# Silu of the first MLP as one ScalarE function, without the VectorE pass, with a new order of steps

## What was changed

For passes 1 and 2 ScalarE writes the Silu of the first product itself. The VectorE instruction at L1117, its semaphore `s1_done` and the factor 0.5 on the gain go; the first product's bank is released by ScalarE's reading instead. The list of steps is another one as well, from its first line to its last; shown are the lines of pass 1. In a step's name `up1.3` is tile 3 of pass 1, `s22.0` state step 22, channel half 0, on whose turn ScalarE makes the exponential of the next state; `cb` is the product with the gates, `x` what is made ahead of a pass, `z`, `p`, `i` and `c` what prepares the scans.

```diff
-   c3.0 i3.1 s10.0 s10.1 p2.0 s11.0 s11.1 c3.1 s12.0 s12.1 p3.0 s13.0 s13.1 s14.0 s14.1 s15.0 s15.1 gate0.0
-   gate0.1 gate0.2 gate0.3 lead1 s16.0 x1.0 s16.1 x1.1 s17.0 s17.1 s18.0 x1.2 x1.3
-up1.0 tanh1.0 mul1.0 x1.4 s18.1 s19.0 cb1.0
-up1.1 tanh1.1 s19.1 z1.0 z1.1 down1.0 z1.2 mul1.1 cb1.1
-up1.2 s20.0 s20.1 unpack0 tanh1.2 s21.0 s21.1 down1.1 mul1.2 cb1.2
-up1.3 tanh1.3 s22.0 down1.2 s22.1 mul1.3 cb1.3
-up1.4 s23.0 tanh1.4 s23.1 s24.0 mul1.4 cb1.4 s24.1 s25.0
-up1.5 tanh1.5 s25.1 s26.0 s26.1 p2.1 down1.3 mul1.5 cb1.5 down1.4 deq0
-up1.6 tanh1.6 s27.0 s27.1 mul1.6 cb1.6
-up1.7 tanh1.7 s28.0 s28.1 mul1.7 cb1.7 z1.3 down1.5 unpack1 p2.2
...
+   c3.0 i3.1 s10.0 s10.1 p2.0 s11.0 s11.1 c3.1 s12.0 s12.1 p3.0 s13.0 s13.1 s14.0 s14.1 lead1 s15.0 s15.1
+   gate0.0 gate0.1 gate0.2 gate0.3 s16.0 x1.0 s16.1 x1.1 s17.0 x1.2 s17.1 s18.0 x1.3
+up1.0 tanh1.0 x1.4 s18.1 s19.0 unpack0 s19.1 mul1.0 cb1.0
+up1.1 z1.0 tanh1.1 down1.0 z1.1 mul1.1 cb1.1
+up1.2 tanh1.2 s20.0 s20.1 z1.2 mul1.2 cb1.2
+up1.3 s21.0 s21.1 tanh1.3 s22.0 s22.1 down1.1 s23.0 mul1.3 s23.1 cb1.3
+up1.4 s24.0 s24.1 down1.2 tanh1.4 s25.0 down1.3 mul1.4 cb1.4
+up1.5 tanh1.5 s25.1 s26.0 mul1.5 cb1.5 down1.4 deq0
+up1.6 tanh1.6 s26.1 s27.0 down1.5 s27.1 mul1.6 p2.1 cb1.6 z1.3
+up1.7 unpack1 tanh1.7 s28.0 s28.1 p2.2 mul1.7 cb1.7
...
@@ up
-                    h1, h3 = (s1_done, fi + 1), (s2_done, (k - 1) * GT + t + 1) if t < GT else (act0_ready, fi + 1)
+                    h1, h3 = (th_ready, fi + 1), (s2_done, (k - 1) * GT + t + 1) if t < GT else (act0_ready, fi + 1)
@@ tanh
-                    nc.scalar.activation(thf[0:rows, :], up1[0:rows, :], ACT.Tanh, scale=0.5).then_inc(th_ready, 1)
+                    nc.scalar.activation(thf[0:rows, :], up1[0:rows, :], ACT.Silu).then_inc(th_ready, 1)
@@ vector
-            link(nc.vector.tensor_scalar(tg[:, 2:3], tg[:, 2:3], 0.5, None, ALU.mult))
@@ mul
-                up1, up3 = PB[bank_of[fi, "h1"]], PB[bank_of[fi, "h3"]]
+                up3 = PB[bank_of[fi, "h3"]]
                 dve.wait_ge(th_ready, fi + 1)
                 if k <= 2:
-
-                    nc.vector.scalar_tensor_tensor(thf[0:r, :], thf[0:r, :], 1.0, up1[0:r, :],
-                                                   ALU.add, ALU.mult).then_inc(s1_done, 1)
                     dve.wait_ge(h3_ready, fi + 1)
-                    dve.wait_ge(s1_done, fi + 1)
```

More of the change, by code:

```diff
@@ L129 @@
 ORDER = """
-i0.0 i0.1 c0.0 c0.1 i1.0 i1.1 p0.0 z0.0 z0.1 z0.2 z0.3 c1.0 c1.1 p0.1 p0.2 lead0 p1.0 s0.0 s0.1 s1.0 p1.1 s1.1
-   s2.0 p1.2 s2.1 s3.0 s3.1 s4.0 i2.0 s4.1 s5.0 s5.1 c2.0 i2.1 s6.0 s6.1 s7.0 s7.1 c2.1 i3.0 s8.0 s8.1 s9.0 s9.1
-   c3.0 i3.1 s10.0 s10.1 p2.0 s11.0 s11.1 c3.1 s12.0 s12.1 p3.0 s13.0 s13.1 s14.0 s14.1 s15.0 s15.1 gate0.0
-   gate0.1 gate0.2 gate0.3 lead1 s16.0 x1.0 s16.1 x1.1 s17.0 s17.1 s18.0 x1.2 x1.3
-up1.0 tanh1.0 mul1.0 x1.4 s18.1 s19.0 cb1.0
-up1.1 tanh1.1 s19.1 z1.0 z1.1 down1.0 z1.2 mul1.1 cb1.1
@@ L136 @@
-up1.2 s20.0 s20.1 unpack0 tanh1.2 s21.0 s21.1 down1.1 mul1.2 cb1.2
-up1.3 tanh1.3 s22.0 down1.2 s22.1 mul1.3 cb1.3
-up1.4 s23.0 tanh1.4 s23.1 s24.0 mul1.4 cb1.4 s24.1 s25.0
-up1.5 tanh1.5 s25.1 s26.0 s26.1 p2.1 down1.3 mul1.5 cb1.5 down1.4 deq0
-up1.6 tanh1.6 s27.0 s27.1 mul1.6 cb1.6
-up1.7 tanh1.7 s28.0 s28.1 mul1.7 cb1.7 z1.3 down1.5 unpack1 p2.2
-up1.8 s29.0 tanh1.8 s29.1 s30.0 mul1.8 cb1.8 down1.6 down1.7 deq1
-up1.9 tanh1.9 down1.8 s30.1 mul1.9 cb1.9 s31.0
-up1.10 s31.1 gate1.0 lead2 s32.0 down1.9 s32.1 tanh1.10 s33.0 gate1.1 mul1.10 cb1.10 s33.1 gate1.2 gate1.3
@@ L145 @@
[L145 to L174, removed]
+i0.0 i0.1 c0.0 c0.1 i1.0 i1.1 z0.0 z0.1 p0.0 z0.2 z0.3 c1.0 c1.1 p0.1 p0.2 lead0 i2.0 p1.0 s0.0 s0.1 s1.0 p1.1
+   s1.1 s2.0 p1.2 s2.1 s3.0 s3.1 s4.0 s4.1 s5.0 s5.1 c2.0 s6.0 i2.1 s6.1 s7.0 s7.1 c2.1 s8.0 i3.0 s8.1 s9.0 s9.1
+   c3.0 i3.1 s10.0 s10.1 p2.0 s11.0 s11.1 c3.1 s12.0 s12.1 p3.0 s13.0 s13.1 s14.0 s14.1 lead1 s15.0 s15.1
+   gate0.0 gate0.1 gate0.2 gate0.3 s16.0 x1.0 s16.1 x1.1 s17.0 x1.2 s17.1 s18.0 x1.3
@@ new lines @@
+up1.9 tanh1.9 s30.1 mul1.9 cb1.9 lead2
+up1.10 tanh1.10 down1.8 s31.0 s31.1 gate1.0 s32.0 s32.1 s33.0 down1.9 gate1.1 mul1.10 cb1.10 gate1.2
+up1.11 gate1.3 down1.10 tanh1.11 mul1.11 s33.1 x2.0 s34.0 s34.1 x2.1
+up1.12 tanh1.12 s35.0 s35.1 s36.0 s36.1 s37.0 x2.2 down1.11 s37.1 mul1.12 x2.3
+up2.0 tanh2.0 x2.4 mul2.0 cb2.0 down1.12 post1.0 s38.0 post1.1
+up2.1 unpack2 s38.1 tanh2.1 s39.0 mul2.1 cb2.1 s39.1
+up2.2 tanh2.2 s40.0 mul2.2 cb2.2 down2.0 down2.1 deq2
+up2.3 tanh2.3 mul2.3 cb2.3
+up2.4 tanh2.4 s40.1 unpack4 z2.0 z2.1 down2.2 down2.3 s41.0 z2.2 mul2.4 deq4 cb2.4
@@ new lines @@
+up2.5 tanh2.5 p3.1 mul2.5 cb2.5 s41.1 s42.0 s42.1
+up2.6 tanh2.6 unpack3 s43.0 mul2.6 cb2.6 down2.4 down2.5 deq3
+up2.7 down2.6 tanh2.7 s43.1 s44.0 p3.2 z2.3 mul2.7 cb2.7 s44.1 s45.0
+up2.8 s45.1 tanh2.8 s46.0 s46.1 lead3 mul2.8 cb2.8
+up2.9 tanh2.9 s47.0 s47.1 mul2.9 cb2.9 down2.7 down2.8 gate2.0 s48.0
+up2.10 tanh2.10 gate2.1 s48.1 s49.0 down2.9 mul2.10 gate2.2 cb2.10
+up2.11 gate2.3 tanh2.11 s49.1 x3.0 down2.10 s50.0 mul2.11 s50.1 x3.1 unpack8 split26
+up2.12 tanh2.12 s51.0 mul2.12 s51.1 s52.0 s52.1 s53.0 split27 s53.1 s54.0
@@ new lines @@
+up3.0 down2.11 down2.12 deq8 tanh3.0 mul3.0 post2.0 post2.1 split28
+up3.1 tanh3.1 unpack5 s54.1 down3.0 mul3.1 deq5 split29
+up3.2 tanh3.2 s55.0 down3.1 down3.2 mul3.2 unpack9 s55.1 split30
+up3.3 deq9 tanh3.3 mul3.3 split31
+up3.4 tanh3.4 s56.0 mul3.4 split32 s56.1
+up3.5 z3.0 down3.3 down3.4 unpack6 z3.1 tanh3.5 z3.2 mul3.5 deq6 split33
+up3.6 tanh3.6 s57.0 s57.1 s58.0 s58.1 unpack10 mul3.6 split34
+up3.7 down3.5 down3.6 deq10 tanh3.7 mul3.7 split35 z3.3
+up3.8 tanh3.8 unpack7 s59.0 down3.7 mul3.8 deq7 split36 down3.8
@@ L175 @@
+up3.9 tanh3.9 s59.1 mul3.9 split37 s60.0
+up3.10 s60.1 tanh3.10 down3.9 unpack11 s61.0 mul3.10 deq11 split38
+up3.11 tanh3.11 mul3.11 split39 s61.1 s62.0 s62.1 down3.10 down3.11 s63.0 s63.1
+up3.12 gate3.0 tanh3.12 mul3.12 split40 gate3.1
+up3.13 tanh3.13 mul3.13 split41 gate3.2
+up3.14 tanh3.14 mul3.14 gate3.3 down3.12 down3.13 split42 down3.14 x4.0 x4.1
 up3.15 tanh3.15 mul3.15 split43
 up4.0 tanh4.0 mul4.0 down3.15 post3.0 post3.1 split44 dsplit4.0
-up4.1 tanh4.1 down4.0 mul4.1 split45 dsplit4.1
@@ L178 @@
[L178 to L188, removed]
@@ L189 @@
-up4.13 down4.12 tanh4.13 mul4.13 split57 dsplit4.13
-up4.14 tanh4.14 mul4.14 dsplit4.14 down4.13
-up4.15 tanh4.15 mul4.15 dsplit4.15 down4.14 down4.15 post4.0 post4.1
+up4.1 tanh4.1 mul4.1 split45 dsplit4.1 down4.0
+up4.2 tanh4.2 mul4.2 split46 down4.1 dsplit4.2
+up4.3 tanh4.3 mul4.3 down4.2 split47 dsplit4.3
+up4.4 tanh4.4 mul4.4 split48 dsplit4.4 down4.3
+up4.5 tanh4.5 mul4.5 split49 down4.4 dsplit4.5
+up4.6 down4.5 tanh4.6 mul4.6 split50 dsplit4.6
+up4.7 tanh4.7 down4.6 mul4.7 split51 dsplit4.7
@@ L192 @@
+up4.8 down4.7 tanh4.8 mul4.8 split52 dsplit4.8
+up4.9 tanh4.9 mul4.9 split53 dsplit4.9 down4.8
+up4.10 down4.9 tanh4.10 mul4.10 split54 dsplit4.10
+up4.11 tanh4.11 down4.10 mul4.11 split55 dsplit4.11
+up4.12 tanh4.12 mul4.12 split56 dsplit4.12 down4.11
+up4.13 tanh4.13 mul4.13 split57 down4.12 dsplit4.13
+up4.14 tanh4.14 mul4.14 down4.13 dsplit4.14
+up4.15 tanh4.15 down4.14 mul4.15 down4.15 dsplit4.15 post4.0 post4.1
 """
@@ L371, in flamingo_kernel @@
             g_ready gT_ready xg_done xnT_ready xT_ready xl_ready whi_ready wlo_ready vhi_ready vlo_ready ahi_ready alo_ready logit_ready er_ready c_ready cP_ready cT_ready
-            h1_ready h3_ready th_ready s1_done s2_done act0_ready act1_ready dn_first dn_done oT_ready oTT_ready
+            h1_ready h3_ready th_ready s2_done act0_ready act1_ready dn_first dn_done oT_ready oTT_ready
             xo_done pb_ready deq_done tg_ready A_ready dve_chain""".split()
@@ L378, in flamingo_kernel @@
          g_ready, gT_ready, xg_done, xnT_ready, xT_ready, xl_ready, whi_ready, wlo_ready, vhi_ready, vlo_ready, ahi_ready, alo_ready, logit_ready, er_ready, c_ready, cP_ready, cT_ready,
-         h1_ready, h3_ready, th_ready, s1_done, s2_done, act0_ready, act1_ready, dn_first, dn_done, oT_ready, oTT_ready,
+         h1_ready, h3_ready, th_ready, s2_done, act0_ready, act1_ready, dn_first, dn_done, oT_ready, oTT_ready,
          xo_done, pb_ready, deq_done, tg_ready, A_ready, dve_chain) = [S[n] for n in names]
```

## What the kernel has to compute

```python
# first MLP, for all tokens
shared = silu(x @ ws1.T) * (x @ ws3.T) @ ws2.T
h1 = einsum('th,efh->etf', x, we1)
h3 = einsum('th,efh->etf', x, we3)
act = silu(h1) * h3
routed = einsum('etf,ehf,te->th', act, we2, c)     # c: the gates of the two best experts
# scan of a state-space layer, 16 states per channel
state = state * exp(d * A) + (d * u) * b
y = sum over the states of state * c
# the whole
x = x + tanh(g_xattn[0]) * scan0(ctx, layernorm(x))
x = x + tanh(g_ffn[0]) * moe(layernorm(x))
x = x + tanh(g_xattn[1]) * scan1(ctx, layernorm(x))
x = x + tanh(g_ffn[1]) * mlp4bit(layernorm(x))
```

## The kernel as it stood

| what | value |
|---|---|
| median of three runs | 512.38 us (510.67 to 513.64) |
| time of the profiled execution | 513.7 us |
| span of its core | 511.6 us |
| TensorE busy | 469.7 us, 92% |
| VectorE busy | 397.8 us, 78% |
| GpSimd busy | 310.9 us, 61% |
| ScalarE busy | 274.6 us, 54% |

### One profiled run, no edit

How to read it: one execution, slowest core, us unless ns; L and a number is a source line. 1 busy time by engine, 2 the same in 40 slices (tenths; PEclk the granted TensorE clock), 3 DMA queues, 4 the chain that set the end, 5 groups by cost and what they waited for, 6 DMA issues and landing times. The chain is left out here.

```text
span 511.6 us, 4912 instructions
## 1 busy us (share of the span) xinstructions
PE 469.7 (92%) x1360; PEld 248.4 (49%) x1360; DVE 397.8 (78%) x503; ACT 274.6 (54%) x435; POOL 310.9 (61%) x267
## 2 busy tenths in 40 slices
PE   3997998299999998999999998999999999999995
PEld 1332442164443443444444444355666566788883
DVE  2499999778997998998989997987898952444442
ACT  2884885243434624443262374477998734555541
POOL 0168998547985666654656875844687662455540
PEclk9979999859998999999999999999999999999998
DMA  7257758214462445224545522233344100100001
GB/s 208 71 167 254 237 177 231 78 63 125 149 190 69 141 106 167 76 69 118 160 130 154 177 86 82 83 97 90 104 135 121 53 0 0 43 0 0 1 0 41
DMA packets 34298, 54.41 MB, mean 106 GB/s; under 512 B 5528, under 2 KB 11336, under 8 KB 34272
## 3 DMA queue, kind: packets, MB, share of 16 engines
q1 hardware_dynamic: 34272, 54.12, 35.6%
HBM read 52.75 MB, written 1.34 MB: 106 GB/s over the span
## 5 line engine op out<-in xcount | busy, mean ns | idle before, releaser
L908 POOL TENSOR_TENSOR hC<-hs,Cs 128x512 f32<-128x512 f32 x128 | 197.8, 1560 | 71.4 <-DVE hs L1028 34.4
L1028 DVE TENSOR_TENSOR_SCAN hs<-dA,dBu 128x512 f32<-128x512 f32 x128 | 151.6, 1213 | 6.4 <-ACT dA L755 0.4
L755 ACT ACTIVATE dA<-delta,nA 128x510 f32<-128x510 f32 x128 | 87.1, 687 | 95.9 <-DVE hs L1028 95.3
L567 PE MATMUL Y<-hC,id_sb 128*128 128x512 f32 x256 | 120.7, 600 | 5.3 <-POOL hC L908 5.2
L649 PE MATMUL PB<-xT,wr 128*128 128x512 f32 x384 | 98.6, 405 | 2.2 <-DVE xT L1072 1.0
L645 PE MATMUL PB<-early,w_sb 128*128 128x512 f32 (+1 forms) x208 | 96.8, 610 | 3.5 <-DVE xT L1072 1.9
L1021 DVE TENSOR_TENSOR dBu<-du,Bs 128x1024 f32<-128x1024 f32 x64 | 90.0, 1407 | 1.7 <-DMA Bs<-rows 1.5
L649 PEld LDWEIGHTS PB<-xT,wr 128*128 128x128 f32 x384 | 71.5, 188 | 24.8 <-issue 7.3
L679 PE MATMUL DN<-act_t,w_sb 128*128 128x512 f32 (+1 forms) x168 | 79.9, 606 | 1.0 <-issue 1.0
L567 PEld LDWEIGHTS Y<-hC,id_sb 128*128 128x128 f32 x256 | 47.9, 191 | 66.8 <-issue 50.6
L645 PEld LDWEIGHTS PB<-early,w_sb 128*128 128x128 f32 (+1 forms) x208 | 39.1, 190 | 55.1 <-issue 49.4
(11 more groups left out here) (119 smaller groups left out, 426.3 us busy)
## 6 DMA issues: line engine op xcount, KB each, us to landing
Bs<-rows SPq DMA_DIRECT2D x64, 256.0 KB, 4.0
Cs<-rows SPq DMA_DIRECT2D x64, 256.0 KB, 4.1
cbs<-rows SPq DMA_DIRECT2D x8, 256.0 KB, 3.5
w_sb<-in_w1T SPq DMA_DIRECT2D x4, 396.0 KB, 5.7
w_sb<-in_w3T SPq DMA_DIRECT2D x4, 396.0 KB, 4.4
w_sb<-in_w2T SPq DMA_DIRECT2D x6, 256.0 KB, 4.5
x_sb<-in_x SPq DMA_DIRECT2D x1, 1024.0 KB, 7.8
pk<-in_pkG SPq DMA_DIRECT2D x4, 256.0 KB, 2.7
```

What stands on the lines that cost most here:

```text
L567: nc.tensor.matmul(Y[j][:, :], id_sb[:, :], hC[:, j, s % RC, :], start=False, stop=(n == DS - 1)).then_inc(y_done[j], 1)
L755: nc.scalar.activation(dA[j][:, :].rearrange("p (b l) -> p b l", b=HB)[:, :, 1:L], delta[:, ph % 2, j, :].rearrange("p (b l) -> p b l", b= ...
L908: nc.gpsimd.tensor_tensor(hC[:, j, s % RC, :], hs[:, s % RH, j, :], Cs[:, s % RBC, :], ALU.mult).then_inc(hc_ready, 1)
L1028: nc.vector.tensor_tensor_scan(hs[:, s % RH, j, :], dA[j][:, :], dBu[:, s % RU, j, :], 0.0, ALU.mult, ALU.add).then_inc(h_ready, 1)
```

## On the chip

The edit cost 0.73% of the run time.

The kernel became slower. Measured beside each other, 11 runs each, it takes 516.58 us (513.48 to 518.33) against 512.86 us of the kernel before; the ratio is 1.0073 with a 95% interval of 1.0053 to 1.0093, or 3.7 us. The profiled execution after took 517.62 us, with a span of 515.8 us.

What follows compares the result with a forecast made beforehand. The prediction took TensorE to bound the stretch from 102 to 339 us; 512.4 us minus 3.5 us of recovered TensorE idle time, with the table loads mostly hidden, gave about 509 us, between 501 and 520.

Steps and rivals of the forecast that it cites:

- TensorE sets the time in the two passes: From first router to end of the first MLP's second half, 102 to 339 us: TensorE idle only 7.3 of 237 us.
- The table loads mostly hide: On ScalarE, idle 131 of the 237 us: some 44 additional Silu table loads of 1283 ns, 56 us, mostly hide.
- The rival that I named: All 56 us of loads delay scans, exceeding VectorE's 41 us slack by 15: about 527 us; slower by over 0.5%: 0.29.
- Half of TensorE's idle time is recovered: In 102 to 339 us, scans and tile products arrive earlier, recovering half of TensorE's 7.3 us idle time: minus 3.5 us.
- faster by over 0.5%: Whole kernel: time falls by over 0.5%, chance 0.46, against 0.25 for within 0.5% and 0.29 for slower.

## Looking back

### Why the prediction was wrong

**The main cause.** The kernel is slower, 516.58 against 512.86 us, because the new list of steps opens gaps in TensorE's work at places outside the tiles of the first MLP. One scan step, `s54.0`, now stands ahead of the copy of the second pass's output on ScalarE, so that the copy comes late; with this step alone put back the kernel took 514.19 us, 2.7 us less by the ratios to the kernel before, 1.0021 against 1.0073. Two more moves rest on waits in the trace within what larger parts of the list cost: one scan half more ahead of a VectorE product in the third pass (about 1.5 us), and two input steps moved in the first 60 us (1.9 us together). With the front and the tail of the old list put back and all else as in the change, the kernel took 510.96 us, 0.9954 of the kernel before; with the old list throughout it took 512.47 us, 1.0001.

**TensorE sets the time in the two passes.** Right. With the old list, 13.7 us less VectorE work and 57 us more ScalarE work left the time as it was, ratio 1.0001.

**The table loads mostly hide.** Right. Forecast were some 44 loads, 56 us; the profile has 40, 51.3 us. With a tanh in the place of the Silu, so that 45 loads went and nothing else moved, the kernel took 516.3 us against 516.58 us. The rival that I named, loads that exceed VectorE's slack and make 527 us, did not come about: the kernel became slower in another way.

On the loads, the page "ScalarE: Activation LUTs" of the Trainium skill, section "Table sets: the hidden batching unit", says that exp and tanh share one table set; the trace agrees: 26 tanh between exponentials had a single load at their line in the kernel before, the 26 Silu have 23 in the kernel after. The same page, section "What ACT_TABLE_LOAD costs", gives 1283 ns for the load and some 1380 ns more for a drain at each switch. The load took 1283 ns here too, but the drain does not show: in the kernel after an exponential ended at 337.01 us, the load began at 337.03, and the next function at 338.32 us, so a switch cost 1.31 us. The measurement decides.

**Half of TensorE's idle time is recovered.** I forecast 3.5 us, on the ground that scans and tile products arrive earlier once the VectorE pass is gone. The size was near by luck; the reason is not borne out. In the two passes, up to the wait for the output copy, the idle time fell from 6.94 to 4.59 us, and the kernel with front and tail put back is 2.4 us faster than the one before. But with the VectorE pass gone and the old list kept, the idle time was 6.81 us and the kernel no faster. So the gain came only with the new order of the two passes, which my sum did not price.

**The step that failed** is the one that the sum left out. I read the new list only to count the loads, and took its other moves to cost nothing; the time was summed over 102 to 339 us alone. Nothing said what the moves do in the first 102 us, at the hand-over to the third pass and behind it. There the list loses 6.1 us, which turns a gain of 2.4 into a loss of 3.7 us. The largest part could have been read from the new list: `s54.0` goes from behind `post2.0`, the copy of the output, to ahead of `up3.0`, so ScalarE must wait for a scan before it may do what the copy for TensorE stands behind; and ScalarE's timeline of the kernel before shows that the exponentials of those scans wait for VectorE, often 1 to 2 us each.

The range of 501 to 520 us held the time, by its width and not by its reasons; the direction did not come, and "faster by over 0.5%" had been given the highest chance, 0.46.

### What to carry to other kernels

Where one list orders all engines, a step moved for one engine moves for all of them: for every moved step ask on each engine which ready work now stands behind its wait, above all just before a hand-over, where TensorE has nothing else to do. Work taken from an engine that does not bound the stretch, or put on one with idle time in it, can be worth nothing; here, with the old list, 57 us more on ScalarE and 13.7 us less on VectorE left the time at 512.47 us, 1.0001 of the kernel before. When a change carries a retuned order with it, measure the two apart: the function alone, and the order's front, middle and end. Here the middle without the function was not run.

### What the runs showed that was not expected

An idle time of TensorE can cost more than its length. In the kernel after, behind the wait of 3.36 us, the granted clock was 0.61 to 0.65 of the full 2.4 GHz for some 9 us, part of it so at the lower level of 1.2 GHz, and eight transposes and twelve products took 1.97 and 4.38 us in place of 1.13 and 3.00 us, 2.2 us in addition. With `s54.0` alone put back the wait was 0.79 us, the clock stayed at 1.00 and the same work took 1.15 and 3.03 us. The length of the wait does not settle it, though: with front and tail put back the wait was 0.80 us, and yet the clock over this work was 0.69, and it took 1.81 and 3.99 us. And behind a wait of 1.95 to 1.96 us that stands near the end of every kernel here, the last six products took 2.66 us in the kernel before and 1.60 us in the kernel after.

The VectorE pass that went had taken 17.5 us, but VectorE's busy time fell by 12.2 us only, as other instructions took longer than before. The twelve of one step of the dequantisation (128x128, L1149 in the kernel after) took 6.9 us in place of 4.8 us. Four of them began within 0.11 us after the start of a GpSimd product of 1.26 to 1.27 us, ended within 0.15 us of its end, and took 1.29 to 1.30 us; the other eight ran while GpSimd was idle and took 0.21 to 0.22 us. A new order also changes such meetings. Why an instruction waits there is not shown.
